# Tail of a graph-attention and top-1 expert kernel: transposes and high/low splits of the expert tiles in twos

## The edit

From tile 97 (`WOVEN`) on, tiles go in pairs, 97 and 98, 99 and 100, and so on. `turn_two` makes the four transposes of a pair into the two halves of one PSUM bank and signals once, `high_two` copies 128x512 elements and `low_two` subtracts 128x512. The matmuls, `norm`, `finish` and `scatter` stay as they were, one tile at a time. The four banks are still taken in rotation, a pair in each now, and the slots of `x0`, `xth` and `xtl` count from `WOVEN`. The first operations of the tail are placed anew: on TensorE the pair 99/100 is turned right after the counts behind tile 97 and before `expert` of tile 98 (before: tile 99 there and tile 100 behind tile 98); on ScalarE `high_two` of this pair stands behind `norm` of tile 100; on VectorE `low_two` of it stands where `low` of tile 99 did, ahead of `positions`.

```diff
@@ -83,7 +83,7 @@
         ps_set = ps_lg[1]
 
         ps_log, ps_tile = ps_lg
-        ps_bx = [ps_xt, ps_z12[1], ps_tile, ps_z12[0]]
+        ps_bx = [ps_z12[1], ps_z12[0], ps_tile, ps_xt]
         ps_by = [ps_z0[1], ps_z0[0], ps_log]
 
 
@@ -324,11 +324,23 @@
 
         def xr(i):
 
-            return 2 + i % 2 if i < WOVEN else i % RB
+            return 2 + i % 2 if i < WOVEN else (i - WOVEN) % RB
+
+        def opens(i):
+
+            return (i - WOVEN) % 2 == 0
+
+        def two(i):
+
+            return slice(xr(i), xr(i) + 2)
+
+        def bank_of(i):
+
+            return ps_bx[(i - WOVEN) // 2 % len(ps_bx)].rearrange("p (r d) -> p r d", d=D)
 
         def before_in(i):
 
-            return max((j for j in range(max(0, i - RB), i) if xr(j) == xr(i)), default=-1)
+            return max((j for j in range(max(0, i - RB - 1), i) if xr(j) == xr(i)), default=-1)
 
         def step_of(i):
 
@@ -338,10 +350,6 @@
 
             i = it * BODY + k - FIRST_STEP * G - LAG_TILE
             return i if 0 <= i < WOVEN else None
-
-        def rows_bank(i):
-
-            return ps_tile if i < WOVEN else ps_bx[i % 4]
 
         def out_of(i):
 
@@ -735,11 +743,15 @@
 
             def high(i):
                 act.wait_ge(b_xt, i + 1)
-                act.copy(xth[:, xr(i), :], rows_bank(i)[:, 0:D]).then_inc(b_hi, 1)
+                act.copy(xth[:, xr(i), :], ps_tile[:, 0:D]).then_inc(b_hi, 1)
+
+            def high_two(i):
+                act.wait_ge(b_xt, i + 2)
+                act.copy(xth[:, two(i), :], bank_of(i)).then_inc(b_hi, 2)
 
             def tile(i):
-                if i + 2 < NT:
-                    high(i + 2)
+                if opens(i) and i + 2 < NT:
+                    high_two(i + 2)
                 if i + 4 < NT:
                     norm(i + 4)
 
@@ -761,19 +773,17 @@
             norm(WOVEN + 1)
             turned_rows(IT, BODY - 1)
             row_moments(IT, G31)
-            high(WOVEN)
+            high_two(WOVEN)
             default_rows(IT, OUT_LEFT - IT * BODY)
             norm(WOVEN + 2)
-            high(WOVEN + 1)
             exponentials(IT, G31)
-            high(WOVEN + 2)
+            norm(WOVEN + 3)
+            high_two(WOVEN + 2)
             default_rows(IT, G30)
-            norm(WOVEN + 3)
+            norm(WOVEN + 4)
             default_rows(IT, G30 + 1)
-            norm(WOVEN + 4)
-            high(WOVEN + 3)
+            norm(WOVEN + 5)
             default_rows(IT, G30 + 2)
-            norm(WOVEN + 5)
             for i in range(WOVEN + 2, NT):
                 g = G30 + 3 + i - WOVEN - 2
                 if g < BODY:
@@ -1260,8 +1270,13 @@
 
             def low(i):
                 dve.wait_ge(b_hi, i + 1)
-                dve.tensor_tensor(xtl[:, xr(i), :], rows_bank(i)[:, 0:D], xth[:, xr(i), :].bitcast(F32),
+                dve.tensor_tensor(xtl[:, xr(i), :], ps_tile[:, 0:D], xth[:, xr(i), :].bitcast(F32),
                                   ALU.subtract).then_inc(b_lo, 1)
+
+            def low_two(i):
+                dve.wait_ge(b_hi, i + 2)
+                dve.tensor_tensor(xtl[:, two(i), :], bank_of(i), xth[:, two(i), :].bitcast(F32),
+                                  ALU.subtract).then_inc(b_lo, 2)
 
             def finish(i):
 
@@ -1278,8 +1293,8 @@
                                          rin[:, r, 0:D], ALU.mult, ALU.add).then_inc(b_fin, 1)
 
             def tile(i):
-                if i + 2 < NT:
-                    low(i + 2)
+                if opens(i) and i + 2 < NT:
+                    low_two(i + 2)
                 finish(i)
 
             dve.wait_ge(s_pc, 10)
@@ -1311,7 +1326,7 @@
             backlog(c)
             whole_tiles(c)
             running(c)
-            low(WOVEN)
+            low_two(WOVEN)
             starts(c)
             passed(c)
             scaled_logits(IT, G31)
@@ -1330,11 +1345,10 @@
             limits(c)
             one_hot(IT, G31)
             advanced(c)
-            low(WOVEN + 1)
             sum_probs(IT, G31)
             probability(IT, G31)
             finish(WOVEN)
-            low(WOVEN + 2)
+            low_two(WOVEN + 2)
             positions(IT, G31)
             own_positions(IT, G31)
             own_rows(IT, G31)
@@ -1344,7 +1358,6 @@
             row_of_token(IT, G31)
             finish(WOVEN + 1)
             last_step(NG - 1)
-            low(WOVEN + 3)
             for i in range(WOVEN + 2, NT):
                 tile(i)
                 if i < WOVEN + 8:
@@ -1493,21 +1506,26 @@
                           skip_group_check=True).then_inc(s_pre, 1)
 
             def turn(i):
-                if i < WOVEN:
-                    ge(pe, b_fin, i)
-                else:
-                    pe.wait_ge(b_lo, i - 3)
+                ge(pe, b_fin, i)
+                pe.wait_ge(b_xf, i + 1)
+                for t in range(KT):
+                    mm = pe.transpose(ps_tile[:, t * P:(t + 1) * P], x0[:, xr(i), t * P:(t + 1) * P], ident[:])
+                mm.then_inc(b_xt, 1)
+
+            def turn_two(i):
+                pe.wait_ge(b_lo, i - 6)
                 if i == WOVEN:
                     pe.wait_ge(s_z1, B)
-                if i == WOVEN + 1:
+                if i == WOVEN + 4:
                     pe.wait_ge(b_fin, WOVEN)
-                if i == WOVEN + 3:
+                if i == WOVEN + 6:
                     pe.wait_ge(s_xfe, B)
-                pe.wait_ge(b_xf, i + 1)
-                dst = rows_bank(i)
-                for t in range(KT):
-                    mm = pe.transpose(dst[:, t * P:(t + 1) * P], x0[:, xr(i), t * P:(t + 1) * P], ident[:])
-                mm.then_inc(b_xt, 1)
+                pe.wait_ge(b_xf, i + 2)
+                for r in range(2):
+                    for t in range(KT):
+                        mm = pe.transpose(bank_of(i)[:, r, t * P:(t + 1) * P],
+                                          x0[:, xr(i + r), t * P:(t + 1) * P], ident[:])
+                mm.then_inc(b_xt, 2)
 
             at = {}
 
@@ -1546,13 +1564,12 @@
 
             def tile(i):
                 expert(i)
-                if i <= WOVEN + 1:
-                    turn(i + 2)
-                if i > WOVEN and i + 3 < NT:
-                    turn(i + 3)
                 if i == WOVEN:
                     fillers(5, ps_z0[0])
                     counts(IT, G31, True)
+                    turn_two(i + 2)
+                if not opens(i) and i + 3 < NT:
+                    turn_two(i + 3)
 
             pe.wait_ge(s_id, 1)
             fillers(20, ps_t)
@@ -1574,9 +1591,8 @@
             pe.wait_ge(s_hb, B - 1)
             fillers(3, ps_z0[0])
             turned_rows(IT, BODY - 1)
-            turn(WOVEN)
+            turn_two(WOVEN)
             fillers(3, ps_z0[0])
-            turn(WOVEN + 1)
             logits(IT, BODY - 1)
             fillers(1, ps_z0[0])
             for i in range(WOVEN, NT):
```

## The computation

```python
def _layernorm(x): ...            # eps 1e-5, over the last axis

def gnn(X, A, Wv, bv, aw, ab, Wk, bk):             # X: 128 graphs x 128 nodes x 256
    Xw = X @ Wv + bv
    sj, si = Xw @ aw[:d, 0], Xw @ aw[d:, 0]
    e = leaky_relu(sj[:, None, :] + si[:, :, None] + ab[0], 0.2)
    alpha = A * exp(e)
    T = alpha / (sum(alpha, axis=-1, keepdims=True) + 1e-12)
    H, Xk = 0, X
    for k in range(3):
        H = H + Xk @ Wk[k] + bk[k]
        Xk = einsum('bij,bjd->bid', T, Xk)
    return relu(H)

def ffn(x, switch_w, switch_b, expert_w, expert_b):  # 16384 tokens, E = 16 experts
    xf = x.reshape(N, D)
    probs = softmax(xf @ switch_w.T + switch_b)
    route_probs, routes = max(probs), argmax(probs)
    pos = (rank of the token among those of its expert)
    capacity = int(1.2 * N / E)
    keep = pos < capacity
    y = einsum('ecd,efd->ecf', buf, expert_w) + expert_b[:, None, :]   # buf: rows by expert
    gathered = y[routes, minimum(pos, capacity - 1)]
    return where(keep, gathered, xf) * route_probs

x = x + gnn(_layernorm(x), adj, ...)
x = x + ffn(_layernorm(x), ...)
```

## The kernel as it stood

| | before |
|---|---|
| median of 3 runs, us | 719.92 (719.31 to 720.56) |
| profiled execution: its time / its span, us | 719.21 / 717.5 |
| TensorE busy | 690.5 us (96%) |
| VectorE busy | 623.9 us (87%) |
| ScalarE busy | 523.6 us (73%) |
| GpSimd busy | 457.5 us (64%) |
| mean granted TensorE clock | 0.989 |

### Its profile

How to read it: one execution, slowest core, us unless ns; L and a number is a source line. 1 busy time by engine, 2 the same in 40 slices (tenths; PEclk the granted TensorE clock), 3 DMA queues, 4 the chain that set the end, 5 groups by cost and what they waited for, 6 DMA issues and landing times.

```text
span 717.5 us, 17931 instructions
## 1 busy us (share of the span) xinstructions
PE 690.5 (96%) x4714; PEld 612.9 (85%) x4714; DVE 623.9 (87%) x3001; ACT 523.6 (73%) x1637; POOL 457.5 (64%) x542
## 2 busy tenths in 40 slices
PE   7999999999999999999999999999999999997991
PEld 6888888889999999999998999998999989885891
DVE  5899999989988988889989988989889988889881
ACT  3667777777777777777777777777777777766770
POOL 6446666656667666666667666666666666567775
PEclk9999999999999999999999999999999999999996
DMA  9976666434345444443344444443344423235640
GB/s 272 226 175 152 167 173 180 150 115 134 115 150 163 148 157 143 140 156 122 120 160 157 156 148 151 133 141 112 127 156 148 152 99 108 85 129 180 176 143 1
DMA packets 95458, 104.33 MB, mean 145 GB/s; under 512 B 10729, under 2 KB 85622, under 8 KB 95360
## 3 DMA queue, kind: packets, MB, share of 16 engines
q1 hardware_dynamic: 77104, 65.97, 30.7%
q0 software_dynamic: 15376, 34.30, 15.2%
q10 hardware_dynamic: 2880, 2.92, 1.5%
HBM read 54.13 MB, written 54.76 MB: 152 GB/s over the span
## 4 chain that ended last, share of the span: by engine, by line
PE 85%; DVE 6%; ACT 3%; issue 2%; DMA 2%; POOL 1%; SPq 1%; POOLq 0%; DVEq 0%
PE ps_z12a L1363 11%; PE ps_z12b L1363 11%; PE ps_lgb L1363 10%; PE ps_z0a L1363 7%; PE ps_z0b L1363 7%; PE ps_lga L1478 6%; PE ps_z0a L1446 4%; PE ps_z0b L1446 4%; PE ps_z12b L1425 4%; PE ps_xt L1465 3%; PE ps_z12a L1425 3%; PE ps_xt L1393 3%; PE ps_lgb L1509 3%; PE ps_t L1414 2%; PE ps_t L1439 2%
## 5 line engine op out<-in xcount | busy, mean ns | idle before, releaser
L587 POOL DMA_INDIRECT out<-lent,tok x143 | 145.8, 1020 | 123.1 <-DVE lent L1277 103.5
L574 POOL DMA_INDIRECT rowbuf<-rows,idx x128 | 130.4, 1019 | 52.4 <-issue 27.2
L519 POOL TENSOR_SCALAR x<-xin,nm,r 128x256 f32<-128x256 f32 x128 | 85.1, 669 | 14.9 <-PE ps_xt L1393 9.1
L733 ACT ACTIVATE x<-rin 128x255 f32<-128x255 f32 x143 | 86.8, 608 | 5.1 <-DMA rin<-rowbuf 5.0
L1478 PEld LDWEIGHTS ps_lga<-swc,xft 128*128 128x128 f32 x512 | 76.4, 190 | 10.8
L654 ACT CAST xth<-ps_xt 128x256 fp32r<-128x256 f32 x128 | 47.2, 369 | 50.7 <-PE ps_xt L1393 50.7
L714 ACT ACTIVATE od<-rows,oc,oa 128x256 f32<-128x256 f32 x128 | 77.2, 603 | 0.1
L875 DVE TENSOR_TENSOR xtl<-ps_xt,xth 128x256 fp32r<-128x256 f32 x128 | 54.3, 424 | 21.4 <-ACT xft L706 19.3
L702 ACT ACTIVATE tm<-al,ri 128x128 f32<-128x128 f32 x128 | 51.5, 402 | 24.4 <-DVE ri L970 21.0
L515 POOL TENSOR_TENSOR r<-ve,mhalf 128x4 f32<-128x4 f32 x31 | 32.2, 1040 | 53.3 <-ACT ve L689 53.3
L1478 PE MATMUL ps_lga<-swc,xft 128*128 128x16 f32 x512 | 65.6, 241 | 0.0
(11 more groups left out here) (223 smaller groups left out, 2336.4 us busy)
## 6 DMA issues: line engine op xcount, KB each, us to landing
rin<-rowbuf SPq DMA_DIRECT2D x143, 130.0 KB
out<-od SPq DMA_DIRECT2D x32, 512.0 KB, 5.6
xin<-in_x SPq DMA_DIRECT2D x31, 512.0 KB, 4.3
ain<-in_adj SPq DMA_DIRECT2D x32, 256.0 KB, 5.1
ewr<-in_ewT SPq DMA_DIRECT2D x16, 256.0 KB, 3.2
ewr<-negs POOLq DMA_DIRECT2D x16, 256.0 KB, 4.9
out<-lent,tok POOLq DMA_INDIRECT x143, 2.6
rowbuf<-rin ACTq DMA_DIRECT2D x1, 2080.0 KB, 19.1
```

The source lines that it names most:

```text
L519: pool.tensor_scalar(x0[:, g % 2, :], xin[:, g % BODY, :], nm1[:, q, g % G:g % G + 1], r1[:, q, g % G:g % G + 1], ALU.add, ALU.mult).then_ ...
L574: pool.indirect_dma_start(out=rowbuf, out_offset=bass.IndirectOffsetOnAxis(ap=idx[:, i:i + 1], axis=0), in_=rows[:, r, :], in_offset=None, ...
L587: pool.indirect_dma_start(out=out.rearrange("g n d -> (g n) d"), out_offset=bass.IndirectOffsetOnAxis(ap=tok[:, i % RY:i % RY + 1], axis=0 ...
L733: act.activation(x0[:, xr(i), 0:D - 1], rin[:, i % RI, 0:D - 1], ACT.Identity, bias=rin[:, i % RI, NMR:NMR + 1], scale=rin[:, i % RI, RSTD ...
```

## Expected

The prediction took GpSimd's run of indirect stores, 1.285 us a tile, to bound the tail; 1.0 us at the scatter and 0.8 us more by 664 us made 1.8 us, giving 721.7 us, range 720.2 to 723.6.

## On the chip

Run time stayed within half a per cent, up by 0.3%.

The changed kernel takes 721.22 us (median) against 719.24 us before, timed in turn on the same chip: a ratio of 1.003, 95% interval [1.0023, 1.0038], 2.0 us slower. Its profiled execution took 721.25 us with a span of 719.2 us (before 719.21 and 717.5). Of the 2.04 us between the two profiled executions, 0.19 us are there already at GpSimd's store near 635 us (635.12 before, 635.31 after), 1.58 us come between that store and the last one, and the rest, some 0.3 us, lies behind the last store and outside of the span.

A forecast was written before the change was run, and what follows sets the result against it.

The forecast's parts named there:

- GpSimd sets the end, though the chain of waits names TensorE: In the tail from 648.12 us: GpSimd's indirect stores set the end, the last 36 steps taking 46.25 us, 1.285 us a tile.
- The steady pairs save nothing: In the steady tail: savings on TensorE or VectorE buy nothing; the saving is some 0.15 us for each pair.
- The estimate of a double low part: On VectorE: a double low part should take about 0.69 us, where a single low part takes 0.418 us.
- The positions begin at 647.5 instead of 645.36, because the double low part of tiles 99 and 100 stands ahead of them and waits for a load: On VectorE early in the tail: positions begin at 647.5 instead of 645.36, behind pair 99/100, turned after tile 100 is normalised.
- 1.0 us is lost at the scatter of the last graphs' rows, 0.8 more by 664 us: On GpSimd: the scatter at 648.12 starts about 1.0 us late, and 0.8 us more is lost by 664 us.
- At 664.46 GpSimd waited for a finish with no slack: On GpSimd at 664.46 in the kernel before: it waited without slack, so the run from there shifts by nearly all the delay.
- 1.0 + 0.8: The predicted sum: 1.0 us at the scatter and 0.8 us more by 664 us, 1.8 us in all.

## Afterwards

### Why the prediction was right, and which step of it was wrong

The prediction was 721.7 us (720.2 to 723.6), slower, with 63%; measured were 721.22 us against 719.24. The main cause of the 2.0 us: in the new order VectorE meets the low part of a pair (tiles 99 and 100) ahead of the positions of the last graphs' rows, and the rows of the pair's second tile land late. VectorE stood idle for 2.26 us, and as it works in order it passed the wait on until the finish of tile 104 began 1.6 us late. The store of tile 104 is the last that holds GpSimd up for more than 0.1 us; behind it GpSimd needs 1.285 us for each store to the end.

- "GpSimd sets the end, though the chain of waits names TensorE" was right. With two of six matmuls left out in the last 34 tiles the kernel took the same time (ratio 1.0005 [0.9997, 1.0014]), and pairs from tile 105 on, which took a quarter off VectorE's busy time there, changed nothing either (1.0002 [0.9992, 1.0012]). Whether the 1.285 us are GpSimd's own work or that of a queue behind it, no run separates. The Trainium skill, Perfetto Trace Analysis, Identifying the Most-Contended Engine, says that the engine with the highest occupancy is the one to improve, and that TensorE's headroom is to be judged by its matmul work against the peak and by its weight loads, not by its matmul busy share. This trace does not agree in the tail: from 680 to 690 us the weight loads are busy for 9.17 us, VectorE for 8.83 and GpSimd for 7.72, and yet it is GpSimd, whose records leave out 0.30 us of every 1.285.
- "The steady pairs save nothing" was right: with pairs only from tile 105 on, the kernel took 719.16 us against 719.24. The estimate of a double low part was right too, 0.69 us. The Trainium skill, VectorE: DVE Perf Modes, The TRN2 errata, gives (N + 151)/0.96 ns for the addition of two fp32 tensors, which it has as exact at 512 and 2048 elements; that is 0.691 us for 512 elements and, as an estimate from it, 0.424 us for 256. This trace has 0.42 and 0.69 for the subtraction.
- "The positions begin at 647.5 instead of 645.36, because the double low part of tiles 99 and 100 stands ahead of them and waits for a load" was right: they began at 647.81, behind an idle time of 2.26 us.
- "1.0 us is lost at the scatter of the last graphs' rows, 0.8 more by 664 us" was the wrong step. The scatter did start 1.1 us late (649.37 against 648.12, less the 0.19 us by which this profile was late already at 635 us), but that is no term of the sum: by the store of tile 103 GpSimd had caught up to 0.4 us. With the low parts moved behind the row indices the scatter started on time and the kernel took 722.13 us, 3.1 us more than before; with only the new order and single tiles it started 0.25 us late and the kernel lost 1.4 us. What counts is the finish of tile 104. It began 1.6 us late in the changed kernel: VectorE was 2.3 us late at the positions and made up 0.7 us by tile 104, with three double low parts in place of seven single ones and no other wait for one. So the whole 1.6 us came by one path, and the near-agreement with 1.0 + 0.8 is in part luck.
- "At 664.46 GpSimd waited for a finish with no slack" misread a row. Its 0.31 us of idle time is the gap that stands between any two stores; the releaser named in it is only the last event, and the finish of that tile, 106, had begun at 662.97, 1.49 us ahead, where a real wait at tile 103 or 105 shows 0.75. The tile without slack was 104: its store came 1.30 us behind the start of its finish before the change, and 1.26 us where it plainly waited. Of these 1.26 us, 0.5 go with the table operations behind the finish, which the prediction did not name.
- Not foreseen was that there were several such places. The pair 99/100 is one, 103/104 another, because rows are loaded by fours from 100 and 104 while pairs count from 97. With the pair 99/100 undone the kernel still took 1.8 us more than before; with its low parts moved out of the way a wait of 1.80 us stood at 103/104; with the rows of tile 104 loaded earlier as well the loss fell from 3.1 to 0.5 us. Only with tiles 97 to 104 all single was it gone.

How the 2.0 us divide between order and pairing can only be bounded: the new order with single tiles costs 1.4 us (0.5 to 1.7 us by its interval), pairs from tile 101 with the old order 1.8 us, a part of it by the TensorE clock, and the two do not add, since they delay the same finish. What is left with the low parts behind the row indices and tile 104 loaded early, 0.5 us, goes with a wait for the pair 113/114; no run removed that pair's wait by itself.

### What to carry to other kernels

Before tiles are put into pairs with one signal, look at when the inputs of both arrive: a pair makes its first tile wait for the second one's rows, most of all where it lies across two loads, and an engine that works in order passes this on to whatever stands behind it. The order can cost as much as the pairing: here the new order cost 1.4 of the 2.0 us without a single pair. Where the end is set by an engine with a fixed pitch, find the last item for which it had to wait (compare the time from the producer's start to the consumer's start with that of a real wait, not the name of the releaser, and look at what else stands between the two where one wait is longer than the others); only what delays that item counts, and a late start of the run that is caught up before it costs nothing. When a wait is moved out of the way, check the next place that waits on the same kind of input before expecting the time back.

### What the runs showed of the hardware

The granted TensorE clock fell to 0.50 (1.2 GHz) after TensorE had been little busy, and how long it stayed there differed much. In the kernel before, where TensorE was busy for 0.26 us of the two up to 650, it was 0.73 from 650 to 652 us, 0.50 to 654 and 0.92 to 656. In the changed kernel it was 0.90, 0.50 and 0.75 in the three windows from 648 to 654 us. With the low parts of tiles 99 and 100 behind the row indices, where TensorE was busy for 1.35 us of the four up to 648, it was 0.50 from 648 to 658 us, and the four transposes of the pair 103/104, which everything there waited for, took 1.09 us instead of the 0.63 us of the changed kernel. TensorE was off the path in the steady tail, but not in this stretch. By the transposes, some 0.5 of that kernel's 3.1 us go with the clock (an estimate from 1.09 less 0.63 us and from the finish of tile 104, 0.54 us later than in the changed kernel); no run has the clock alone changed.

GpSimd's indirect stores of 128 rows of 256 values kept a pitch of 1.285 us over 38 tiles, within 0.1 us in all, in each kernel without a late finish there: with single tiles and with pairs, and with two of six matmuls left out.
